# The first microseconds of a mixture-of-experts kernel: order of the first transfers, of the first splits, and banks of the first shared unit

## The edit

SyncE's queue now begins with tile 0 of x, then the second chunk of the shared weights, then the early constants; the logits move behind the first chunk of weights in ScalarE's queue. The first up product becomes a plain float32 matmul like the first gate product. The third step's gate and up products go to the banks OB and D[0] and no longer to G[0] and U[0], so they do not wait for the first step's multiply; the counting products of the routing move from the end of the second step into the third. ScalarE does the exponential of the logits ahead of the split of the first chunk, and splits the second chunk ahead of the first gelu; the second split of x goes behind the third gelu. VectorE searches the top two ahead of its two low halves, and its first memset covers 128 columns where it covered 512.

```diff
@@ -301,17 +301,23 @@
 
             return r // 2 if isinstance(r, int) else r >> 1
 
+        def g_bank(q):
+
+            return OB if q == 2 else G[q % 2]
+
+        def u_bank(q):
+
+            return D[0] if q == 2 else U[q % 2]
+
         @block.sync
         def _(sp):
-            sp.dma_start(logits[:], cond).then_inc(cond_in, 16)
-
             def load_shared(k):
                 c = slice(k * CH, (k + 1) * CH)
                 sp.dma_start(sh_raw[:, c], shared_w[:, c]).then_inc(shared_in[k], 16)
 
             sp.dma_start(acc[:, 0:N], xT[:, 0:N]).then_inc(x0_in, 16)
+            load_shared(1)
             sp.dma_start(const_sb[:, 0:C_EARLY], const[:, 0:C_EARLY]).then_inc(const_in, 16)
-            load_shared(1)
             load_shared(2)
             for t in range(1, TILES):
                 sp.dma_start(acc[:, t * N:(t + 1) * N], xT[:, t * N:(t + 1) * N]).then_inc(x_in[t - 1], 16)
@@ -401,44 +407,39 @@
                 if j == NB - 1:
                     last.then_inc(down_done, 1)
 
-            def plain_unit(v, after_step=()):
-
-                x = (x_hl[:, 0, v * N:(v + 1) * N], x_hl[:, 1, v * N:(v + 1) * N])
-                for j in range(NB):
-                    q = NB * v + j
-                    gate, up = (slice((2 * j + k) * P, (2 * j + k + 1) * P) for k in range(2))
-                    if q >= 2:
-                        pe.wait_ge(gelu_done, q - 1)
-                    if q == 0:
-                        pe.wait_ge(shared_in[0], 16)
-                        pe.wait_ge(x0_in, 16)
-                        pe.matmul(G[0][:], sh_raw[:, gate], acc[:, 0:N], start=True, stop=True).then_inc(gate_done, 1)
-                        pe.wait_ge(sh_hi_done, 1)
-                        pe.wait_ge(x_hi_done, 1)
-                        pe.matmul(U[0][:], sh_hi[:, up], x[0], start=True, stop=False)
-                        pe.wait_ge(sh_lo_done[0], 1)
-                        pe.matmul(U[0][:], sh_lo[:, up], x[0], start=False, stop=False)
-                        pe.wait_ge(x0_lo_done, 1)
-                        pe.matmul(U[0][:], sh_hi[:, up], x[1], start=False, stop=True).then_inc(up_done, 1)
-                    elif q == 2:
-                        pe.wait_ge(sh_hi_done, 2)
-                        pe.wait_ge(mul_done, q - 1)
-                        for bank, c in ((G[0], gate), (U[0], up)):
-                            pe.matmul(bank[:], sh_hi[:, c], x[0], start=True, stop=False)
-                            pe.matmul(bank[:], sh_hi[:, c], x[1], start=False, stop=False)
-                        pe.wait_ge(sh_lo_done[1], 1)
-                        pe.matmul(G[0][:], sh_lo[:, gate], x[0], start=False, stop=True).then_inc(gate_done, 1)
-                        pe.matmul(U[0][:], sh_lo[:, up], x[0], start=False, stop=True).then_inc(up_done, 1)
-                    else:
-                        product(G[j % 2][:], (sh_hi[:, gate], sh_lo[:, gate]), x, True, True).then_inc(gate_done, 1)
-                        if q >= 2:
-                            pe.wait_ge(mul_done, q - 1)
-                        product(U[j % 2][:], (sh_hi[:, up], sh_lo[:, up]), x, True, True).then_inc(up_done, 1)
-                    if q >= 2:
-                        plain_down(q - 2)
-                    for k, f in after_step:
-                        if k == j:
-                            f()
+            def first_unit():
+
+                raw, x = acc[:, 0:N], (x_hl[:, 0, 0:N], x_hl[:, 1, 0:N])
+                gate, up = ([slice((2 * j + k) * P, (2 * j + k + 1) * P) for j in range(NB)] for k in range(2))
+                pe.wait_ge(shared_in[0], 16)
+                pe.wait_ge(x0_in, 16)
+                pe.matmul(G[0][:], sh_raw[:, gate[0]], raw, start=True, stop=True).then_inc(gate_done, 1)
+                pe.matmul(U[0][:], sh_raw[:, up[0]], raw, start=True, stop=True).then_inc(up_done, 1)
+
+                pe.wait_ge(sh_hi_done, 1)
+                pe.wait_ge(x_hi_done, 1)
+                pe.matmul(G[1][:], sh_hi[:, gate[1]], x[0], start=True, stop=False)
+                pe.wait_ge(sh_lo_done[0], 1)
+                pe.matmul(G[1][:], sh_lo[:, gate[1]], x[0], start=False, stop=False)
+                pe.wait_ge(x0_lo_done, 1)
+                pe.matmul(G[1][:], sh_hi[:, gate[1]], x[1], start=False, stop=True).then_inc(gate_done, 1)
+                product(U[1][:], (sh_hi[:, up[1]], sh_lo[:, up[1]]), x, True, True).then_inc(up_done, 1)
+
+                pe.wait_ge(sh_hi_done, 2)
+                for bank, c in ((g_bank(2), gate[2]), (u_bank(2), up[2])):
+                    pe.matmul(bank[:], sh_hi[:, c], x[0], start=True, stop=False)
+                    pe.matmul(bank[:], sh_hi[:, c], x[1], start=False, stop=False)
+                count_products()
+                pe.wait_ge(sh_lo_done[1], 1)
+                pe.matmul(g_bank(2)[:], sh_lo[:, gate[2]], x[0], start=False, stop=True).then_inc(gate_done, 1)
+                pe.matmul(u_bank(2)[:], sh_lo[:, up[2]], x[0], start=False, stop=True).then_inc(up_done, 1)
+                plain_down(0)
+
+                pe.wait_ge(gelu_done, 2)
+                product(G[1][:], (sh_hi[:, gate[3]], sh_lo[:, gate[3]]), x, True, True).then_inc(gate_done, 1)
+                pe.wait_ge(mul_done, 2)
+                product(U[1][:], (sh_hi[:, up[3]], sh_lo[:, up[3]]), x, True, True).then_inc(up_done, 1)
+                plain_down(1)
 
             def unit(v, par, this, before, ring, t=None, buf=None, after_step=()):
 
@@ -538,7 +539,7 @@
                                      start=True, stop=True)
                 last.then_inc(tables_done, 1)
 
-            plain_unit(0, [(1, count_products)])
+            first_unit()
             pe.wait_ge(x_hi_done, 2)
             pe.wait_ge(x_lo_done, 1)
             unit(1, 0, "s", "s", 0, t=1)
@@ -590,6 +591,7 @@
         def _(act):
 
             act.dma_start(sh_raw[:, 0:CH], shared_w[:, 0:CH]).then_inc(shared_in[0], 16)
+            act.dma_start(logits[:], cond).then_inc(cond_in, 16)
             act.wait_ge(warm_ready, 1)
             act.activation(unused[:, 0:1], g[3][:, 0:1], ACT.Exp)
 
@@ -606,11 +608,12 @@
                 c = slice(k * CH, (k + 1) * CH)
                 act.activation(sh_hi[:, c], sh_raw[:, c], ACT.Copy).then_inc(sh_hi_done, 1)
 
-            split_shared(0)
             act.wait_ge(negmax_ready, 1)
             act.activation(expd[:], logits[:], ACT.Exp, bias=negmax[:, 1:2], scale=1.0,
                            accum_out=expsum[:, 0:1]).then_inc(exp_done, 1)
+            split_shared(0)
             split_x(0)
+            split_shared(1)
             act.activation(unused[:, 1:2], g[3][:, 0:1], ACT.Gelu_apprx_tanh)
 
             def split_weights(v, par, k):
@@ -692,14 +695,13 @@
             def early_gelu(q):
 
                 act.wait_ge(gate_done, q + 1)
-                act.activation(g[q % NB][:], G[q % 2][:], ACT.Gelu_apprx_tanh).then_inc(gelu_done, 1)
+                act.activation(g[q % NB][:], g_bank(q)[:], ACT.Gelu_apprx_tanh).then_inc(gelu_done, 1)
 
             early_gelu(0)
-            split_shared(1)
             early_gelu(1)
             split_x(1)
+            early_gelu(2)
             split_x(2)
-            early_gelu(2)
             split_shared(2)
             split_x(3)
             early_gelu(3)
@@ -797,7 +799,7 @@
                 dve.wait_ge(dve_step, n)
 
 
-            dve.memset(g[3][:], 1.0).then_inc(warm_ready, 1)
+            dve.memset(g[3][:, 0:P], 1.0).then_inc(warm_ready, 1)
             dve.wait_ge(cond_in, 16)
             seen(step(dve.reduce_max(negmax[:, 0:1], logits[:], AX.X)))
             dve.tensor_scalar(negmax[:, 1:2], negmax[:, 0:1], -1.0, None, ALU.mult).then_inc(negmax_ready, 1)
@@ -816,13 +818,13 @@
                 dve.tensor_tensor(x_hl[:, 1, c], acc[:, c], x_hl[:, 0, c].bitcast(f32), ALU.subtract
                                   ).then_inc(done, 1)
 
-            split_shared(0)
             dve.wait_ge(exp_done, 1)
             seen(step(dve.reciprocal(expsum[:, 1:2], expsum[:, 0:1])))
             seen(step(dve.tensor_scalar(probs[:], expd[:], expsum[:, 1:2], None, ALU.mult)))
-            split_x(0, x0_lo_done)
             seen(step(dve.max(top[:], probs[:])))
             found = step(dve.max_index(top_i[:], top[:], probs[:]))
+            split_shared(0)
+            split_x(0, x0_lo_done)
             summed = step(dve.tensor_tensor(topsum[:, 0:1], top[:, 0:1], top[:, 1:2], ALU.add))
             seen(found)
             index = step(dve.tensor_copy(top_f[:], top_i[:, 0:K]))
@@ -1030,7 +1032,7 @@
 
                 dve.wait_ge(gelu_done, q + 1)
                 dve.wait_ge(up_done, q + 1)
-                dve.tensor_tensor(g[q % NB][:], g[q % NB][:], U[q % 2][:], ALU.mult).then_inc(mul_done, 1)
+                dve.tensor_tensor(g[q % NB][:], g[q % NB][:], u_bank(q)[:], ALU.mult).then_inc(mul_done, 1)
 
             normal_weights()
             plain_multiply(0)
```

## The computation

```python
rw = softmax(router_logits)                  # cond_8, 128 x 8
w, sel = top_k(rw, 2); w = w / w.sum(-1)
dense_w = zeros((B, E)).at[arange(B)[:, None], sel].add(w)
mlp = lambda x, g, u, d: (gelu(x @ g) * (x @ u)) @ d     # 128 -> 512 -> 128
x = x + sum(dense_w[:, e] * mlp(x, *skill[e]) for e in 8) + mlp(x, *shared)
x = x + x @ W_base.T + b_base + 2.0 * lora(x, As, Bs, cond_8)
# x is 128 x 32 x 128
```

## The kernel as it stood

| | |
|---|---|
| median of three runs | 256.36 us (256.3 to 258.39) |
| profiled execution, its own time | 257.0 us |
| its span on the core | 255.2 us |
| TensorE matmul busy | 250.6 us, 98% |
| VectorE busy | 226.1 us, 89% |
| ScalarE busy | 179.6 us, 70% |
| GpSimd busy | 152.8 us, 60% |
| share of TensorE in the chain that ended last | 92% |

### Its profile

How to read it: one execution, slowest core, us unless ns; L and a number is a source line. 1 busy time by engine, 2 the same in 40 slices (tenths; PEclk the granted TensorE clock), 3 DMA queues, 4 the chain that set the end, 5 groups by cost and what they waited for, 6 DMA issues and landing times.

```text
span 255.2 us, 5243 instructions
## 1 busy us (share of the span) xinstructions
PE 250.6 (98%) x1215; PEld 207.7 (81%) x1215; DVE 226.1 (89%) x403; ACT 179.6 (70%) x332; POOL 152.8 (60%) x461
## 2 busy tenths in 40 slices
PE   7999999999999999999999999999999999999995
PEld 6767898989898989898888888888888878888874
DVE  4789789998989998989999999999986898989892
ACT  6864877777777777777777787776856556666652
POOL 0796793948585949490864356534200999999000
PEclk9999999999999999999999999999999999999999
DMA  7805233343333333333333113330000001111112
GB/s 201 315 3 206 83 126 125 126 123 126 123 123 123 123 123 123 123 125 124 126 123 123 41 82 123 123 113 11 1 5 0 0 0 42 44 41 42 41 44 82
DMA packets 7186, 23.95 MB, mean 94 GB/s; under 512 B 1152, under 2 KB 1920, under 8 KB 7168
## 3 DMA queue, kind: packets, MB, share of 16 engines
q1 hardware_dynamic: 7024, 23.50, 26.9%
q10 hardware_dynamic: 144, 0.26, 0.3%
HBM read 21.66 MB, written 2.10 MB: 93 GB/s over the span
## 4 chain that ended last, share of the span: by engine, by line
PE 92%; DVE 4%; issue 1%; ACT 1%; DVEq 0%; ACTq 0%
PE D L365 9%; PE U L365 9%; PE G L366 9%; PE G L365 9%; PE U L366 9%; PE U L367 9%; PE G L367 9%; PE D L366 9%; PE D L367 9%; PE D L399 1%; PE OB L510 1%; PE OB L365 1%; PE OB L367 1%; PE OB L366 1%; DVE a_lo L943 1%
## 5 line engine op out<-in xcount | busy, mean ns | idle before, releaser
L1215 POOL CAST xg<-x_hl 128x64 fp32r x249 | 69.6, 330 | 32.9 <-issue 32.8
L642 ACT ACTIVATE g<-G 128x512 f32<-128x512 f32 (+1 forms) x94 | 55.6, 592 | 44.4 <-DVE a_lo L943 22.4
L957 DVE TENSOR_TENSOR g<-g,U 128x512 f32<-128x512 f32 (+1 forms) x94 | 63.5, 676 | 14.2 <-PE U L367 7.5
L943 DVE TENSOR_TENSOR a_lo<-g,a_hi 128x512 fp32r<-128x512 f32 (+1 forms) x97 | 68.6, 708 | 0.0
L629 ACT ACTIVATE a_hi<-g 128x512 fp32r<-128x512 f32 (+1 forms) x97 | 59.7, 616 | 0.7 <-DVE g L1111 0.7
L1265 POOL TENSOR_TENSOR w_raw<-y 128x32 f32 x128 | 39.1, 344 | 17.1 <-DVE y L971 17.1
L937 DVE TENSOR_TENSOR w_lo<-w_raw,w_hi 128x512 fp32r<-128x512 f32 x62 | 43.9, 709 | 0.3 <-ACT w_hi L623 0.3
L623 ACT ACTIVATE w_hi<-w_raw 128x512 fp32r<-128x512 f32 x69 | 43.0, 623 | 0.0
L365 PE MATMUL D<-a_hi,w_hi 128*128 128x512 f32 (+2 forms) x92 | 33.4, 364 | 0.2 <-DVE a_lo L943 0.2
L366 PE MATMUL D<-a_lo,w_hi 128*128 128x512 f32 (+2 forms) x92 | 32.5, 354 | 0.0
L367 PE MATMUL D<-a_hi,w_lo 128*128 128x512 f32 (+2 forms) x92 | 32.4, 353 | 0.0
(11 more groups left out here) (205 smaller groups left out, 504.0 us busy)
## 6 DMA issues: line engine op xcount, KB each, us to landing
w_raw<-skill_w SPq DMA_DIRECT2D x23, 768.0 KB, 4.3
acc<-xT SPq DMA_DIRECT2D x8, 256.0 KB, 6.3
out_dram<-w_raw SPq DMA_DIRECT2D x7, 256.0 KB, 2.0
y<-shared_w SPq DMA_DIRECT2D x2, 256.0 KB, 5.0
y<-shared_w ACTq DMA_DIRECT2D x1, 256.0 KB, 2.7
cond_er<-condT SPq DMA_DIRECT2D x16, 4.0 KB
out_dram<-w_raw SPq DMA_DIRECT2D x2, 128.0 KB, 1.7
const_sb<-const SPq DMA_DIRECT2D x1, 213.0 KB, 6.3
```

The source lines that it names most:

```text
L642: act.activation(g[(ring + j) % NB][:, 0:w], G[j % 2][:, 0:w], ACT.Gelu_apprx_tanh).then_inc(gelu_done, 1)
L943: dve.tensor_tensor(a_lo[a][:, 0:w], U[q % 2][:] if early else g[a][:, 0:w], a_hi[a][:, 0:w].bitcast(f32), ALU.subtract).then_inc(alo_done, 1)
L957: dve.tensor_tensor(U[j % 2][:] if early else g[a][:, 0:w], g[a][:, 0:w], U[j % 2][:, 0:w], ALU.mult).then_inc(mul_done, 1)
L1215: last = pool.tensor_copy(x[:, :, i * S:(i + 1) * S], x_hl[:, :, ds(row[i], S)])
```

## Timing with the edit

Change in run time: +0.48%.

The changed kernel takes 258.36 us (median of 22 runs, 258.09 to 259.48). The kernel before, in 22 runs beside it, takes 257.29 (256.28 to 258.39); the three runs that were known ahead gave 256.36. The ratio is 1.0048, with a 95% interval from 1.0035 to 1.0061: slower by half a per cent, clear of noise, well under 1%.

A forecast was written before the change was run, and what follows sets the result against it. It took TensorE's unbroken matmuls to bound the kernel; 0.35 us from the smaller memset, less 0.17 or more for the plain up product, gave 0 to 0.2 us gained: 256.2 us, range 255.2 to 257.4.

The forecast's parts named there:

- Removed terms on TensorE: Start of TensorE: memset of 128 columns takes 0.15 us for 0.50, so warming and first gate product come 0.35 us earlier.
- No wait for the split halves: First blocks on TensorE: no wait for x, split halves or banks ends last, so moving transfers removes no wait costing time.
- Caught up: Routing on VectorE starts about 1 us later, ScalarE's first gelu some 1.5 us later; both delays should be made up.
- The rival named in the prediction: Second gate block: late logits delay x's low half, TensorE stands about 1 us: 257.3 us; no chance of its own.
- The pace of TensorE: First up product: plain form costs 0.17 us more; without an earlier rise in pace, part of the remaining gain goes.

The follow-up runs named there:

- logits ahead of the first chunk: The changed kernel with the logits moved before the first chunk of weights in ScalarE's queue: median 259.1 us, ratio 1.0054, in two groups.
- all transfers in the old order: The changed kernel with the queue order of before (logits first on SyncE, constants before the second chunk): 257.19 us, ratio 0.9993.
- logits ahead, ten warming products: The changed kernel with the logits before the first chunk in ScalarE's queue and ten warming products for seven: 257.82 us, ratio 1.0004.

## Review

### Why the prediction was wrong

**What happened.** The kernel became slower by 1.07 us (258.36 for 257.29, ratio 1.0048) because of the new order of transfers. With 256 KB of x at the head of SyncE's queue and the logits behind the first 256 KB of weights on ScalarE's, the logits were there 2.5 us later (5.66 for 3.12) and the first chunk of weights, which had released ScalarE's first split at 3.44, released TensorE only at 4.93. Putting the logits alone back at the head, x behind them, brought the first chunk by 3.91 us and 257.01 us of time, level with the kernel before (ratio 0.999). The new order of transfers alone, in the kernel before, cost 0.67 us; the new order of work alone cost nothing (257.19 beside 257.31). The larger part of the loss came with the late logits: TensorE had to wait for the split halves that are made behind work on the logits, and that put the third step of the first unit back by about 1 us.

**Removed terms on TensorE: the memset right, the first product wrong.** It was forecast that the warming products (the matmuls on a constant tile ahead of the first real one) and the first gate product come 0.35 us earlier. The warming products came 0.41 earlier, the gate product 0.10 later. With x issued 0.45 us earlier beside the first chunk, and the second chunk 0.94 us earlier, the first chunk came more than a microsecond later, and the earlier end of warming only opened a gap of 0.50 us.

**No wait for the split halves: the step that failed.** The prediction saw that in the kernel before no wait for a transfer or a split half ends last, and concluded that moving transfers is harmless. It followed the late logits (by 1 us; they were 2.5 late) only into the routing on VectorE and ScalarE's first gelu, both to be caught up. But in the new order of work ScalarE's exponential of the logits stands ahead of its splits, and VectorE's low halves stand behind the top-two search; late logits hold all of these up. The changed kernel with two more warming products, where TensorE does not stand still before its first product, still took 258.16 us. Its profile beside the one with the logits alone put back:

| start or end in us | logits put back | nine warming products | later by |
|---|---|---|---|
| logits at VectorE | 3.22 | 5.62 | 2.40 |
| exponential on ScalarE starts | 3.61 | 6.01 | 2.40 |
| first gate product starts | 4.72 | 5.08 | 0.36 |
| first up product ends | 6.75 | 7.34 | 0.59 |
| third gelu starts, when TensorE releases it | 9.79 | 11.44 | 1.65 |
| TensorE's wait for VectorE's low half in the third unit ends | 22.74 | 24.40 | 1.66 |
| span | 254.8 | 256.4 | 1.6 |

Between the first up product and the third gelu TensorE loses 1.06 us. There it waits 0.24 us for x's high half, 0.24 for the weights' low half and 0.42 for x's low half; with the logits put back no product of the second block waits for a half.

**From the third gelu on, the same time.** The third gelu is ScalarE's gelu of the first unit's third step; it waits for TensorE in all six profiles with the new order of work, and from its start to the end of the wait in the third unit they all take the same:

| profiled execution | logits at VectorE | third gelu starts | the wait ends | between | time |
|---|---|---|---|---|---|
| logits alone put back | 3.22 | 9.79 | 22.74 | 12.95 | 256.64 |
| logits ahead of the first chunk | 4.21 | 10.42 | 23.34 | 12.92 | 257.08 |
| all transfers in the old order | 3.23 | 10.81 | 23.75 | 12.94 | 257.58 |
| nine warming products | 5.62 | 11.44 | 24.40 | 12.96 | 258.13 |
| logits ahead, ten warming products | 4.15 | 11.47 | 24.41 | 12.94 | 258.14 |
| changed kernel | 5.66 | 12.49 | 25.43 | 12.94 | 259.11 |

The time is 246.6 to 246.9 us more than the start of the third gelu in each. So what differs between these kernels is how soon TensorE gets there.

**Caught up: right for the routing.** With nine warming products the profile's chain runs from the logits over VectorE, which shows no wait there from 8 us on, and looks as if the late routing set the end. VectorE's fourth multiply does start 3.09 us after the third gelu there, where it starts 2.67 or 2.68 after it in four of the other five. But the wait ends at the same distance, so these 0.4 us were taken up on the way. The first gelu came 2.9 us later than in the kernel before (9.38 for 6.53) and not 1.5; the third waited for TensorE and not for it.

**The rival named in the prediction** was that the logits land so late that the low half of x is not there for the second gate block and TensorE stands 1 us: 257.3 us. With nine warming products this is what the trace shows, at nearly that price (0.90 us in three waits, 0.42 of them for the low half of x). The prediction had named it and left it out of its sum. That the waits alone make the difference is read from the traces; late logits with the exponential put back behind the splits were not tried.

**The pace of TensorE.** The prediction allowed for the up product to lose if the pace does not rise earlier. In the profiled execution, where TensorE stood still for 0.50 us before the first product, it stayed slow until about 10.2 us: split products of 512 columns took 0.43 us each and later 0.23. That is 1.2 and 2.2 columns per ns, near the two levels of 1.2 and 2.4 GHz (the granted clock in the profile's rows reads 1.00 throughout and does not show it). Part 1 of "TensorE: Matmul & The Clock Gate" in the Trainium skill says that the throttled clock is the default and that activity releases it; the trace agrees in that the pace came up only after matmuls had run, at 6.46 us before and near 10.2 in the changed kernel. Five of 22 executions of the changed kernel lie at 259.0 to 259.5, none of the 12 with nine warming products do: so closing the gap takes 0.2 us off the median and about 1 off those five. Over all kernels, such a slow group shows where the first product waits for the first chunk (14 of 46 executions, with the new transfers alone and with the logits ahead of the first chunk counted in) and in none of the 24 with nine or ten warming products. That the slow group is the one with the late pace is inferred from one profile, and a standstill does not decide the pace by itself: with the logits ahead of the first chunk TensorE stood still for 0.96 us and was fast by 6.4 us, and with all transfers in the old order it did not stand still, yet its gate product took 1.99 us and its up product, to 7.79, still 1.36 (0.86 at the fast pace).

**The size.** The forecast of 256.2 also rested on three runs of the kernel before with a median of 256.36; over 22 it was 257.29. Against its own base the forecast was 0.16 us faster; against the later one the outcome was 1.07 slower.

Open: which transfer held the first chunk up, and how the loss divides between late logits and late first chunk. Late logits with an early first chunk were not tried. Early logits with a late first chunk took 257.82 us with ten warming products, level with the kernel before beside it (257.69); with seven the executions fall into two groups, 257.1 to 257.9 and 259.1 to 259.4. The 17 faster executions of the changed kernel are taken to go as the ones with nine warming products do; none of them was profiled.

### What to carry to other kernels

A transfer on which nobody waits is not free to move. Look at which transfers are then under way beside it and when their readers would start. Then follow the moved transfer to its first reader and to everything that stands behind that reader on the same engine, and not only along the use of its own data: here 4 KB of logits held up an exponential, and behind it the splits that TensorE needed. Behind 256 KB of weights the logits landed 4.4 us after their issue, at the head of SyncE's queue 2.4 to 2.5, and at the head of ScalarE's with x beside them 3.4.

The chain that a profile prints can be one of two ways that end together. A stretch that stays the same over several kernels (here 12.9 us behind the third gelu) shows ahead of which point the difference arises.

### What the runs showed that was not expected

An addition of one column per partition on VectorE took 1.24 us in the changed kernel, and 0.14 before. The timeline of the changed kernel:

```profile
8.07 1.63 POOL L1160 TENSOR_TENSOR sh_lo<-y,sh_hi 128x512 fp32r<-128x512 f32 x1 [1.77 <-ACT sh_hi L609]
8.49 1.24 DVE L828 TENSOR_TENSOR topsum<-top 128x1 f32<-128x1 f32 x1
```

GpSimd's split of the second chunk, which in the kernel before ran beside other work, now lies over it; the addition ended at 9.73 us and the split at 9.70. The page "SBUF — State Buffer" of the Trainium skill ("SBUF: two separate sides") says that a VectorE operation with two SBUF inputs and a GpSimd operation that reads SBUF exclude each other for a whole instruction; the trace agrees with that, and in the old order of work with the new transfers, where the split ran from 9.64 us, the same addition (at 8.11) took 0.14. With the logits put back the split lay from 6.71 to 8.01 us over the next such operation, which took 1.30 us for 0.17, without loss of time. So in the changed kernel about 1.1 us of the routing's delay came from this collision; since the routing's delay was taken up, it is not shown to have cost time, and what the time would be without it wasn't tried.

A second operation on VectorE seems to have been held up by GpSimd; this is read from the times alone. The cast of the expert numbers took 0.17 us with the new transfers alone and 0.47 in the kernel before, but 0.95 to 1.25 in all six profiles with the new order of work:

```profile
20.30 0.95 DVE L919 CAST expert_i<-expert_f 1x23 int32<-1x23 f32 x1
```

That is with nine warming products; it ended at 21.25 us. GpSimd had begun two splits of x at 19.91 that took 2.56 us together, so the first of them ended near 21.2 (an estimate, half of the pair). In the six profiles the cast ended 9.77 to 9.81 us after the third gelu started, whenever it began, and this is where a VectorE that was 0.4 us late was level again.

The spread changed as well: with nine warming products 12 executions lay within 0.17 us, beside 1.95 us for the kernel before in the same session. Why was not looked into.
